# Fewer warm-up matmuls, an earlier gate mean on GpSimd, and another order of the last TensorE stages in a two-layer convolution kernel

**Profile.** One profiled execution on the slowest core, in us unless ns is written; L12 is line 12 of the kernel. 1 busy time (PEld: TensorE's weight loads), 2 busy tenths in 40 slices (PEclk: granted clock), 3 DMA queues, 4 the chain that ended last, 5 costly groups with the idle time before them and its releaser, 6 DMA issues.

```text
span 138.7 us, 3843 instructions; the slowest of 8 cores (137.9 to 138.7 us)
## 1 busy us (share of the span) xinstructions
PE 121.8 (88%) x1430; PEld 65.0 (47%) x1430; DVE 113.0 (81%) x229; ACT 79.6 (57%) x148; POOL 91.2 (66%) x174
## 2 busy tenths in 40 slices
PE   0139999899999999899999999999999999997930
PEld 0129999446553444344444454444355344544500
DVE  0669999938967989999999899989998765887870
ACT  5333259271628488475776686487465845193770
POOL 7860587976789998995998769677965625600030
PEclk9999999999999999999999999999999999999996
DMA  4896999998997408985995796568956975003006
GB/s 138 177 298 241 185 208 185 220 211 196 211 205 180 103 5 184 213 192 133 213 216 116 173 215 138 123 144 195 212 128 147 218 177 192 5 0 151 0 31 272
DMA packets 12130, 22.71 MB, mean 164 GB/s; under 512 B 2256, under 2 KB 4560, under 8 KB 12112
## 3 DMA queue, kind: packets, MB, share of 16 engines
q1 hardware_dynamic: 12112, 22.47, 68.3%
HBM read 2.96 MB, written 2.10 MB: 36 GB/s over the span
## 4 chain that ended last, share of the span: by engine, by line
PE 60%; DVE 13%; DMA 9%; SPq 6%; ACT 4%; issue 4%; DVEq 0%; ACTq 0%
PE zps L985 37%; PE wps L1077 8%; DMA xin<-x_in 5%; PE wps L1066 5%; SPq L315 5%; DMA rep<-hl 4%; DVE pre L844 3%; PE hps L1011 2%; ACT slope L588 2%; DVE xs L772 2%; DVE wsum L904 2%; DVE xs L780 1%; PE zps L1077 1%; PE hps L1054 1%; PE sps L1044 1%
## 5 line engine op out<-in xcount | busy, mean ns | idle before, releaser
L985 PE MATMUL zps<-rep,whi 96*32 96x512 f16 (+1 forms) x768 | 64.4, 384 | 0.4 <-DMA rep<-hl 0.4
L985 PE MATMUL zps<-rep,wlo 96*32 96x512 f16 (+1 forms) x384 | 37.9, 383 | 0.0
L985 PEld LDWEIGHTS zps<-rep,whi 96*32 96x32 f16 (+1 forms) x768 | 20.5, 95 | 26.8 <-issue 7.1
L844 DVE SCALAR_TENSOR_TENSOR pre<-zps,bias,slope 128x1024 f32<-128x1024 f32 (+1 forms) x17 | 20.7, 1217 | 6.2 <-ACT slope L588 6.2
L588 ACT ACTIVATE slope<-zps,slope_b,par 128x1024 f32<-128x1024 f32 (+1 forms) x17 | 19.3, 1144 | 10.8 <-PE zps L985 10.8
L442 POOL TENSOR_TENSOR gate<-gx,colp 128x1024 f32<-128x1024 f32 x8 | 19.9, 2486 | 4.3 <-DVE pre L893 3.9
L417 POOL TENSOR_TENSOR hl<-gx,hl 128x1024 f16<-128x1024 f32 x7 | 15.3, 2190 | 0.7 <-ACT hl L553 0.2
L1077 PE MATMUL wps<-wsum,v_blk 128*128 128x512 f32 x28 | 13.8, 614 | 0.6 <-DVE wsum L904 0.6
L985 PEld LDWEIGHTS zps<-rep,wlo 96*32 96x32 f16 (+1 forms) x384 | 10.3, 96 | 7.5
L944 PE MATMUL zps<-ones_all 128*128 128x128 f32 x88 | 13.5, 318 | 0.0
L866 DVE SCALAR_TENSOR_TENSOR gate<-thw,gate 128x1024 f32<-128x1024 f32 x8 | 12.8, 1605 | 0.0
(11 more groups left out here) (165 smaller groups left out, 216.9 us busy)
## 6 DMA issues: line engine op xcount, KB each, us to landing
rep<-hl SPq DMA_DIRECT2D x64, 136.0 KB, 3.0
rep<-hl SPq DMA_DIRECT2D x32, 131.8 KB, 2.8
rep<-hl SPq DMA_DIRECT2D x32, 127.5 KB, 3.1
xin<-x_in SPq DMA_DIRECT2D x3, 512.0 KB, 9.6
out<-xin SPq DMA_DIRECT2D x3, 512.0 KB, 3.1
xin<-x_in SPq DMA_DIRECT2D x2, 256.0 KB, 3.4
w_cat<-cat_in SPq DMA_DIRECT2D x1, 512.0 KB, 10.4
out<-xin SPq DMA_DIRECT2D x2, 256.0 KB, 3.0
```

Source lines behind the costliest of these rows:

```text
L844: v.scalar_tensor_tensor(pre[k][:, at], zps[k][:, at], col("bias", n.layer, k), slope[k][:, at], ALU.add, ALU.max, accum_out=sums[:, i:i + ...
L985: ins = t.matmul(zps[k][g * CG:(g + 1) * CG, half * HALF:(half + 1) * HALF], w[0:used, la, k, d, :], rows, start=(d == 0 and p == 0), stop ...
```

**Timings so far.**

| what | value |
|---|---|
| median of 3 runs | 140.92 us (140.6 to 141.47) |
| profiled execution's own time | 140.58 us |
| span of its slowest core, first to last instruction | 138.7 us (cores: 137.9 to 138.7) |
| TensorE matmul busy | 121.8 us (88%) |
| VectorE busy | 113.0 us (81%) |
| GpSimd busy | 91.2 us (66%) |
| ScalarE busy | 79.6 us (57%) |
| mean granted TensorE clock of the cores | 0.985 to 0.992 |

**Reference program.**

```
# x: 4 x 1024 x 32 x 32, f32; 32 groups of 32 channels; done twice (two layers)
def layer(x):
    gx = groupnorm(x)                                   # per group, b*32 groups
    hw = w_hw @ concat(rowmean(gx), colmean(gx)) + b_hw
    gate = gx * sigmoid(hw_rows) * sigmoid(hw_cols)
    x1 = groupnorm_per_channel(gate) * gn_w + gn_b
    br1 = prelu(conv3x3(gx, w_b1)) + gx                 # padding 1
    br2 = prelu(conv3x3_dilated2(gx, w_b2)) + gx
    x2 = w_cat @ concat(br1, br2) + b_cat
    x11, x21 = softmax(mean(x1)), softmax(mean(x2))     # over the 32 channels
    weights = sum_c x11*x2 + x21*x1
    return x + gx * sigmoid(weights)
```

**Change tried.** Three lists or stages are edited. On GpSimd the mean of item 1's gate (`gate_mean`, one 128x1 operation) moves from the loop, where it followed `scale_bases`, to the place before `scale_bases` in the prologue. ("Ahead of its block scalings" means these last two block matrices; `scale_blocks` stays ahead of it.) On TensorE the 4 warm-up calls (8 matmul records of ones) at the end of the prologue are gone. In TensorE's epilogue `weights_gx` of the last item is cut into its halves of three matmuls, with the logits matmuls `mean_x2` of the last item moved from before `constants` of the item before to after the first half, and the second half after `weights` of the item before.

```diff
@@ GpSimd's prologue
                        (half_scale, 1), (deviation, 2), (half_scale, 2), (normalise, 2), (low, 2), (gate_columns, 0),
-                       (gate_columns, 1), (totals, 0), (gate_mean, 0), (scale_blocks, 0), (gate_rstd, 0), (scale_bases, 0)],
+                       (gate_columns, 1), (totals, 0), (gate_mean, 0), (scale_blocks, 0), (gate_rstd, 0), (gate_mean, 1),
+                       (scale_bases, 0)],
@@ TensorE
-            def weights_gx(n):
+            def weights_gx(n, halves=range(2)):
...
-                for half in range(2):
+                for half in halves:
...
+            def gx_half(half):
+                def stage(n):
+                    weights_gx(n, (half,))
+                return stage
@@ the end of TensorE's prologue
-                       (fifth, 0),
-                       (warm_up(wps, 4), 0)],
+                       (fifth, 0)],
@@ TensorE's epilogue
-                      [(conv(0, 6), 0), (mean_x2, -1), (conv(6, 12), 0), (weights_gx, -1), (mean_x2, 0),
-                       (constants, -1), (weights, -1), (weights_gx, 0), (constants, 0),
+                      [(conv(0, 6), 0), (mean_x2, -1), (conv(6, 12), 0), (weights_gx, -1), (constants, -1),
+                       (gx_half(0), 0), (mean_x2, 0), (weights, -1), (gx_half(1), 0), (constants, 0),
                        (half(weights, 0), 0), (half(weights, 1), 0)])
```

**Estimate beforehand.** The prediction took TensorE to bound the kernel where the first two edits act. It summed 0.75 us (head) and 0.3 us (end) to 1.05 us off 140.92, or 139.9 us, with 139.1 to 140.8 us in 8 cases of 10.

**After the run.** Run time went up by 0.73%.

The changed kernel is slower: 142.33 us median of 21 runs (140.98 to 145.45) against 140.8 us (140.47 to 144.23) for the kernel before. The ratio is 1.0073, with a 95% interval from 1.0051 to 1.0096. Each ratio here leaves out runs in which the cores of one die were over 1% longer than the other's at a lower clock, or which took over 1.5% more than the fastest of the same kernel; six of the 21 of the changed kernel are such runs, and as they show the same fallen cores as the others (three or four in each), the ratio puts the loss low (the two medians give 1.011).

The account below looks back on a forecast made before the run.

Parts of the forecast that it names:

- 0.75 us from the head: Prologue: removing warm-ups frees 1.09 us of TensorE's chain, but item 0's logits come only about 0.75 us earlier.
- Carried through the loop, in which TensorE hardly waits: Loop: the 0.75 us won at the head was to last through it, as TensorE hardly waits there.
- I estimate that they have, narrowly: Head: replicas of item 1 were to have landed by about 35.5 us, so that removing warm-ups frees 1.09 us.
- late copies under the warm-ups: Head, rival: item 1's replicas land after 36.6 us on the slowest core, warm-ups only filled a wait; 141.3 us.
- The last ends 0.3 us earlier: Epilogue: VectorE's last two updates start at about 132.85 in place of 133.07 us; the last ends 0.3 us earlier.
- The mean's move: Head, GpSimd: item 1's gate mean, done at about 40.55 us, lets ScalarE's square follow earlier logits at about 41.0.

**Why the prediction was wrong.**

The prediction was 139.9 us, with 139.1 to 140.8 as its range: 0.75 us from the head, by removing 1.09 us of warm-ups and letting ScalarE follow with the moved mean, and 0.3 us from the end. The kernel took 142.33 us against 140.8 us; the ratio is 1.0073 (1.0051 to 1.0096). Neither gain arrived, and a loss came on top.

**The main cause: TensorE, now early, stood idle for 0.86 us ahead of item 1's logits, and behind that wait the clock of some cores fell to 1.2 GHz for nearly 7 us.** With the warm-ups removed and the mean moved, and nothing else changed, the ratio was 1.0112 and four runs of four had a core at a mean clock of 0.969 or less. With the whole change and matmuls of zero weights filling 0.8 us ahead of item 1's logits, the ratio was 0.9979 and none of four runs had such a core. One fall costs that core about 2.6 us: with the warm-ups removed and the mean moved, one core of the profile took 102.01 us from item 0's first convolution to item 6's input matmuls, where its neighbours took 99.14 to 99.58. The profiles have nine cores with this wait, and two of them fell right behind it. The time is that of the slowest of eight cores: in the changed kernel 34 of 168 cores were at 0.969 or less, one in five, and that left such a core in 17 runs of 21. By an estimate from these counts, four cores a run with this wait, each falling in 2 cases of 9, give a fallen core in about 6 runs of 10; the rest may be late copies (below) or the small counts. Where the falls of the runs without a profile stood is not on record.

**"Carried through the loop, in which TensorE hardly waits" was the step that failed.** TensorE hardly waited before because it was late enough; the next in line, as the traces read, was GpSimd. Against the start of item 0's first convolution, TensorE began item 0's weight matmuls 0.82 us earlier on core 5 (19.07 in place of 19.89 us). ScalarE's split of item 3's input, which waits for GpSimd, began 0.85 us later (22.55 in place of 21.70 us). ScalarE takes its stages in order, so item 0's tanh, item 0's update and item 1's second PReLU on VectorE were late behind it, and TensorE stood before the logits of item 1: they began 28.13 us after item 0's first convolution on core 1, in place of 27.69 us. At item 1's weight matmuls the lead was gone: 33.60 to 33.88 us from item 0's first convolution on the cores without a fall or a copy later than 1.2 us, against 33.70 to 33.72 before. So the forecast 0.75 us would have been missing without any fall: where the filler kept every clock up, the stretch to item 6's input matmuls took 99.08 to 99.29 us, against 99.24 to 99.30 before.

GpSimd itself lost time because VectorE's operations had moved against it. Before the change, in the timeline of core 5, two of its small operations of one column ran at 0.19 us:

```profile
40.99 0.19 POOL L471 TENSOR_TENSOR small<-small 128x1 f32<-128x1 f32 x1
...
45.97 0.19 POOL L399 TENSOR_TENSOR small<-small 128x1 f32<-128x1 f32 x1
```

and after it, with the two VectorE operations beside which they ran and what ScalarE waited for:

```profile
41.49 1.24 POOL L471 TENSOR_TENSOR small<-small 128x1 f32<-128x1 f32 x1
...
46.56 0.95 POOL L399 TENSOR_TENSOR small<-small 128x1 f32<-128x1 f32 x1
```

```profile
41.40 1.28 DVE L905 SCALAR_TENSOR_TENSOR wsum<-gate,small,pre 128x1024 f32<-128x1024 f32 x1
...
46.24 1.22 DVE L867 SCALAR_TENSOR_TENSOR gate<-thw,gate 128x1024 f32<-128x1024 f32 x1
```

```profile
47.54 1.24 ACT L554 ACTIVATE hl<-xin,small 128x1024 f16<-128x1024 f32 x1 [3.79 <-POOL small L399]
```

Each of the two ended within 0.1 us of the end of the VectorE operation (42.68 and 47.46 us). The Trainium skill, "SBUF — State Buffer", section "SBUF: two separate sides", says that the two engines share a port pair as an exclusive lock, and that the loser blocks for the whole instruction. The rows agree. Between the two, GpSimd's gate product took 2.36 in place of 3.34 us, which made up for the first of them; the second put off the split by most of its 0.85 us. No run changed GpSimd's work alone, so this link is read from the traces and not tested.

**"I estimate that they have, narrowly" was wrong on most cores.** The copies for item 1 had landed in time only on one core of the profiled execution of the changed kernel, its slowest run; the others waited 0.2 to 3.1 us (leaving aside core 4, delayed by item 0's copies). Behind the waits of 3.1 and 1.7 us two cores fell to the low clock as well, while one with a wait of 2.1 us did not. The rival that the prediction named, late copies under the warm-ups, was thus real, but its price was put at the lost gain alone and not at the clock; and that late copies aren't the main cause rests on four runs: with the later wait filled, by matmuls that run only after the place where these two clocks fell, no clock fell. The profile of that kernel has waits for copies of 0.3 and 0.9 us only, so what longer ones cost it was not seen.

**"The last ends 0.3 us earlier" was right in kind for VectorE (its last update ended 0.46 us earlier against item 6's input matmuls) and wrong for the kernel.** The end is a stream of stores of 2.9 us that begins behind GpSimd's last operation, and that operation, like the update of item 6 ahead of it, did not move against item 6's input matmuls: 9.66 us both times. With the new order of the last stages alone the ratio was 1.0011 (0.9983 to 1.0038). The prediction followed the compute to its end and stopped short of the stores.

The mean's move was forecast rightly as what lets ScalarE follow. It seems to have made the outcome worse: with the warm-ups removed and the mean left in its old place, TensorE was held up to 0.8 us at item 0's constants, the wait at item 1's logits stood on one core of eight, the ratio was 1.0002, and 3 of 10 runs had a core that fell, against four of four with the mean moved (on another chip).

What stays open is why this wait is the dangerous one. Idling 1.1 to 1.3 us at the place of the warm-ups brought no fall in ten runs, and neither did the waits of 0.6 us ahead of item 1's weight matmuls on all cores of the kernel before. What the two falls behind item 1's logits have in common is a wait of 0.28 or 0.29 us less than 3 us ahead of the one of 0.86 us; seven other cores had both waits and kept their clock.

**What to carry to other kernels.**

Work that only fills time on TensorE may keep it in step with the engines behind it: before removing it, follow what the early start will wait for two stages later, on every engine that is nearly full there, and price an idle stretch on TensorE by what the clock may do behind it, not by its length alone. With eight cores and the slowest one counting, a fall that took one core in five left few runs without one. At the end of a kernel, carry the sum through the stores: a gain in what feeds the rear of a stream isn't a gain.

**What the runs showed of the hardware that was not expected.**

- TensorE's granted clock fell from 1.00 to 0.50 behind a wait of 0.86 us, with one of about 0.3 us ahead of it and matmuls between, on two cores of nine that had both, and it stayed there for nearly 7 us of full work; behind a wait of 3.1 us it stayed for about 10 us. Idle stretches of 1.1 to 1.3 us elsewhere left it at 1.00.
- A GpSimd operation on one column took 0.19 us in one kernel and 1.24 us in the next, by nothing but its place against a VectorE operation of 1.28 us.
- SyncE's issue of one copy took 0.6 us as a rule, but on every core of every kernel here some took 1 to 2.5 us. In the changed kernel's profile one that started at about 30 to 31 us took 2.47 to 3.07 us on cores 2, 3, 6 and 7, and these are the four cores that waited over 1 us for the copies of item 1.
